# Six banks for the early squares, spreads at earlier slots, and the last row block's chain placed first behind the last square

**Trace summary.** How to read it: one execution, slowest core, us unless ns; L and a number is a source line. 1 busy time by engine, 2 the same in 40 slices (tenths; PEclk the granted TensorE clock), 3 DMA queues, 4 the chain that set the end, 5 groups by cost and what they waited for, 6 DMA issues and landing times.

```text
span 1146.6 us, 14187 instructions
## 1 busy us (share of the span) xinstructions
PE 995.1 (87%) x5306; PEld 481.6 (42%) x5306; DVE 805.4 (70%) x1704; ACT 424.7 (37%) x633; POOL 196.7 (17%) x173
## 2 busy tenths in 40 slices
PE   5999799985999896989999999899898988676095
PEld 3334345432444342434444445344444443334075
DVE  6787999479921997677577665468577777855936
ACT  5573201010000100456664463156564544564130
POOL 2352000000000332113121221022131211321000
PEclk7899999997999998999999999999999998565569
DMA  6484513402024240404040212231040100004900
GB/s 210 167 232 148 150 37 110 110 1 74 1 74 92 85 122 10 115 1 115 1 91 25 46 70 46 70 65 51 1 115 1 40 3 1 6 1 187 398 1 20
DMA packets 88196, 88.70 MB, mean 77 GB/s; under 512 B 76672, under 2 KB 76864, under 8 KB 81984
## 3 DMA queue, kind: packets, MB, share of 16 engines
q1 hardware_dynamic: 86080, 85.70, 25.6%
q0 software_dynamic: 2048, 2.10, 0.7%
HBM read 53.71 MB, written 18.35 MB: 63 GB/s over the span
## 4 chain that ended last, share of the span: by engine, by line
PE 59%; DVE 24%; issue 9%; ACT 3%; DMA 2%; POOL 2%; DVEq 0%; SPq 0%; ACTq 0%; POOLq 0%
PE psum L1234 12%; PE psum L1235 12%; PE psum L1236 12%; DVE xaug L829 3%; PE psum L1433 2%; PE psum L1283 2%; PE psum L1430 2%; PE psum L1282 2%; DMA arena<-xw_scratch,idx 2%; DVE sm L684 2%; DVE vals L858 2%; DVE idx L865 2%; DVE arena L792 2%; POOL arena L467 1%; PE psum L1263 1%
## 5 line engine op out<-in xcount | busy, mean ns | idle before, releaser
L1234 PE MATMUL psum<-Rhi,arena 128*128 128x512 f16 x960 | 369.7, 385 | 39.1 <-DVE arena L786 39.1
L1235 PE MATMUL psum<-Rlo,arena 128*128 128x512 f16 x960 | 369.3, 385 | 0.0
L1236 PE MATMUL psum<-Rhi,arena 128*128 128x512 f16 x960 | 368.5, 384 | 0.0
L1234 PEld LDWEIGHTS psum<-Rhi,arena 128*128 128x128 f16 x960 | 94.9, 99 | 157.9 <-issue 32.6
L1236 PEld LDWEIGHTS psum<-Rhi,arena 128*128 128x128 f16 x960 | 95.1, 99 | 116.7 <-issue 6.1
L1235 PEld LDWEIGHTS psum<-Rlo,arena 128*128 128x128 f16 x960 | 95.0, 99 | 112.0 <-issue 14.0
L467 POOL DMA_INDIRECT arena<-xw_scratch,idx x64 | 63.5, 993 | 349.8 <-DVE idx L865 303.3
L472 POOL TENSOR_TENSOR arena<-arena 128x512 f32<-128x512 f32 (+3 forms) x40 | 46.4, 1159 | 221.6 <-DVE arena L1028 221.6
L476 POOL TENSOR_TENSOR arena<-arena 128x512 f32<-128x512 f32 (+3 forms) x40 | 45.3, 1133 | 220.1 <-ACT arena L603 220.0
L497 ACT ACTIVATE sm<-sm 128x1 f32<-128x1 f32 (+4 forms) x24 | 4.9, 206 | 199.1 <-DVEq L667 199.1
L829 DVE CUSTOM_DVE_ANT_0 xaug<-Rhi,arena 128x2048 bf16<-128x2048 f16 x32 | 73.2, 2288 | 4.8 <-ACT arena L504 4.0
(11 more groups left out here) (263 smaller groups left out, 1588.4 us busy)
## 6 DMA issues: line engine op xcount, KB each, us to landing
arena<-in_adj_dram SPq DMA_DIRECT2D x32, 1024.0 KB, 6.4
rt_scratch<-arena SPq DMA_DIRECT2D x16, 1024.0 KB, 8.7
Rhi<-rt_scratch SPq DMA_DIRECT2D x16, 512.0 KB, 14.4
Rlo<-rt_scratch SPq DMA_DIRECT2D x16, 512.0 KB, 14.9
arena<-xw_scratch,idx POOLq DMA_INDIRECT x64, 3.5
arena<-in_x_dram SPq DMA_DIRECT2D x1, 512.0 KB, 4.3
xb_scratch<-arena SPq DMA_DIRECT2D x1, 512.0 KB, 3.9
xw_scratch<-arena SPq DMA_DIRECT2D x1, 512.0 KB, 7.9
```

The costliest lines, as they stand in the source:

```text
L1234: mm(o[:, :], hi, Rhi[:, k, cs], start=(k == 0), stop=False)
L1235: mm(o[:, :], hi, Rlo[:, k, cs], start=False, stop=False)
L1236: ins = mm(o[:, :], lo, Rhi[:, k, cs], start=False, stop=(k == NB - 1))
```

**Old kernel.**

| what | value |
|---|---|
| time, median of 3 runs | 1151.11 us (1150.08 to 1152.32) |
| the profiled execution | 1148.53 us, span 1146.6 us |
| PE busy | 995.1 us, 87% |
| DVE busy | 805.4 us, 70% |
| ACT busy | 424.7 us, 37% |
| POOL busy | 196.7 us, 17% |
| chain that ended last, by engine | PE 59%, DVE 24%, issue 9% |

**Task.**

```python
# layer 2: A is normalised, squared, normalised again; the 4 largest of each row are kept
S = _laplacian(A)            # A * dinv[:, None] * dinv[None, :]
S = _poly(S, theta)          # I + t0 * S + t1 * S @ S
S = _laplacian(S)
rank = jnp.argsort(jnp.argsort(-S, axis=-1), axis=-1)
S = S * jnp.where(rank < k, 1.0, 0.0)
x = (S @ x) @ W.T + b
...
# layer 3: hyperbolic distances of all pairs of nodes, weighed by sigmoid attention and adj
adj_att = jax.nn.sigmoid(left[:, None] + right[None, :] + b_att[0]) * adj
x_local = logmap(x[:, None, :], x[None, :, :], c)
support_t = jnp.einsum('ij,ijd->id', adj_att, x_local)
return proj(expmap(x, support_t, c), c)
```

**Change tried.** The chunks of row blocks 0 to 6 go round six banks, instead of two at a time. The transposes of x1 and the product x1 W use banks 6 and 7, which the spreads also use, and wait for the copies out of them. The spreads' second set stands two slots earlier (54), the third ten slots earlier (88). The first node group has row blocks 0 to 4 instead of 0 to 5 and is turned at slot 127 instead of 128; [6, 7] is split, so that there are nine groups instead of eight. Behind the last square, `maxima` and `positions` of row block 15 stand at slot 256 ahead of the units' work, its gather first in slot 257, its weighting at 258, its turn at slot 263 instead of 266, and so its four units start at 264 to 273 (slots 8 to 17 counted from 256). The SyncE queue has the load of row block 6 ahead of the turn of 7, and the load of 5 behind that turn.

```diff
-        groups = [[0, 1, 2, 3, 4, 5], [6, 7], [8, 9], [10, 11], [12], [13], [14], [15]]
+        groups = [[0, 1, 2, 3, 4], [5, 6], [7], [8, 9], [10, 11], [12], [13], [14], [15]]
-        FIRST_SLOT = 125
-        FIRST_TURN = 128
+        FIRST_SLOT = 126
+        FIRST_TURN = 127
-        turn_slot = [FIRST_TURN] + [16 * (ms[-1] + 1) + LAG for ms in groups[1:]]
+        turn_slot = [FIRST_TURN, 133] + [16 * (ms[-1] + 1) + LAG for ms in groups[2:-1]] + [16 * NB + 7]
...
-        top_order = [0, 3, 1, 2, 6, 4, 5] + list(range(7, NB))
+        top_order = [0, 3, 1, 2, 4, 6, 5] + list(range(7, NB))
         def square_bank(m, c):
-            if m == 0:
-                return c
-            if m == 1:
-                return 4 + c % 2
-            if m == 5:
-                return 2 + c
-            return c % 2
+            return (NC * m + c) % 6 if m < 7 else c % 2
...
@@ sync
-            for m in range(5, 8):
+            for m in range(5, 7):
                 turn(m)
                 store_turned(m)
             sp.wait_ge(products_done, 1)
             sp.dma_start(x2, xb_dram.rearrange("(b p) d -> p b d", p=P)).then_inc(x2_loaded, 16)
             load_row(6)
+            turn(7)
             load_row(5)
+            store_turned(7)
@@ gpsimd
             for t in range(FIRST_SLOT, END_SLOT):
+                if t == 16 * NB + 1:
+                    gather(NB - 1)
                 if piece(t, 3) is not None:
                     difference(piece(t, 3))
...
-                if t % 16 == 2 and t // 16 - 1 < NB:
+                if t % 16 == 2 and t // 16 < NB:
                     gather(t // 16 - 1)
@@ vector
-            early_folds = [{1: [(0, 0), (0, 1), (0, 2), (0, 3)], 2: [(1, 0)], 4: [(1, 1)], 6: [(1, 2)], 8: [(1, 3)], 10: [(2, 0)],
-                            12: [(2, 1)], 15: [(2, 2)]},
-                           {1: [(3, 1)], 6: [(3, 2)], 8: [(3, 3)], 10: [(4, 0)], 12: [(4, 1)], 15: [(4, 2)]}]
+            early_folds = [{1: [(0, 0), (0, 1), (0, 2), (0, 3)], 5: [(1, 0), (1, 1)], 9: [(1, 2), (1, 3)], 13: [(2, 0), (2, 1)]},
+                           {1: [(2, 2), (2, 3)], 4: [(3, 0), (3, 1)], 9: [(3, 2), (3, 3)], 13: [(4, 0), (4, 1)]}]
             times_r(0, V["u1"])
-            fold(2, 3)
-            fold(3, 0)
             diag(1, V["u1"])
             times_r(1, V["v2"])
...
             diag(2, V["cvec"])
+            fold(4, 2)
             fold(4, 3)
...
             weighted(0)
-            fold(6, 0)
-            fold(6, 1)
             top(1)
             weighted(3)
             for c in range(NC):
                 fold(5, c)
-            fold(6, 2)
+            fold(6, 0)
+            fold(6, 1)
             top(2)
             weighted(1)
+            fold(6, 2)
+            top(4)
+            weighted(2)
             fold(6, 3)
             top(6)
-            weighted(2)
-            top(4)
+            weighted(4)
             operand_ones(nat_low)
             operand_ones(nat_first)
+            top(5)
             weighted(6)
+            node_terms(0, 0)
             fold(7, 0)
-            top(5)
-            weighted(4)
-            weighted(5)
-            node_terms(0, 0)
+            node_terms(0, 1)
             fold(7, 1)
-            for k in range(1, 4):
-                node_terms(0, k)
+            node_terms(0, 2)
+            node_terms(0, 3)
...
             for t in range(FIRST_SLOT, END_SLOT):
+                m = t // 16
+                if t == FIRST_SLOT:
+                    weighted(5)
+                    fold(7, 2)
+                    for c in range(NC - 1):
+                        scale(7, c)
+                elif t % 16 == 0 and m - 1 < NB:
+                    fold(m - 1, NC - 1)
+                    scale(m - 1, NC - 1)
+                    maxima(m - 1)
+                    if m == NB:
+                        positions(m - 1)
+                elif t % 16 == 1 and m < NB:
+                    positions(m - 1)
                 for k in range(4):
                     if node_phase(t, k) is not None:
                         node_terms(node_phase(t, k), k)
...
-                if t % 16 == 0 and m - 1 < NB:
-                    fold(m - 1, NC - 1)
-                    scale(m - 1, NC - 1)
-                    maxima(m - 1)
-                elif t % 16 == 1 and m - 1 < NB:
-                    positions(m - 1)
-                elif t % 16 == 5 and m - 1 < NB:
+                if t == 16 * NB + 2 or t % 16 == 5 and m < NB:
                     weighted(m - 1)
@@ tensor
-                        if at in ((1, 0, 1), (3, 2, 0), (6, 0, 2)):
+                        if at in ((1, 0, 1), (3, 1, 2), (5, 2, 0)):
                             for q in range(2):
-                                spread(NC * (1, 3, 6).index(m) + q)
-                        if at in ((1, 0, 2), (3, 2, 1), (6, 0, 3)):
+                                spread(NC * (1, 3, 5).index(m) + q)
+                        if at in ((1, 0, 2), (3, 1, 3), (5, 2, 1)):
                             for q in range(2, NC):
-                                spread(NC * (1, 3, 6).index(m) + q)
+                                spread(NC * (1, 3, 5).index(m) + q)
```

More of the change, by code:

```diff
@@ L235, in slice_of @@
             return slice(groups[g][0], groups[g][-1] + 1)
-        fold_order = [(m, c) for m in range(5) for c in range(NC)] + [(6, 0), (6, 1)] + [(5, c) for c in range(NC)] + [
-            (6, 2), (6, 3)] + [(m, c) for m in range(7, NB) for c in range(NC)]
+        fold_order = [(m, c) for m in range(NB) for c in range(NC)]
         folded_at = {mc: i + 1 for i, mc in enumerate(fold_order)}
@@ L538, in _ @@
                 act.wait_ge(x1_turned, q + 1)
-                nc.scalar.copy(x1T[:, q * CW:(q + 1) * CW], bank[2 + q % 2][0:D, :]).then_inc(x1T_out, 1)
+                nc.scalar.copy(x1T[:, q * CW:(q + 1) * CW], bank[6 + q % 2][0:D, :]).then_inc(x1T_out, 1)
             for h in range(2):
                 act.wait_ge(xw_ready, h + 1)
-                nc.scalar.copy(nat_x[:, HALF[h], :], bank[4 + h][:, :].rearrange("p (b d) -> p b d", b=8)).then_inc(xw_out, 1)
+                nc.scalar.copy(nat_x[:, HALF[h], :], bank[6 + h][:, :].rearrange("p (b d) -> p b d", b=8)).then_inc(xw_out, 1)
             scale_row(3)
@@ L924, in node_terms @@
                 xb = x2[:, bl, :]
-                tb = tb_first if g == 0 else tb_low[:, 0:nb, :]
-                nat = nat_first if g == 0 else nat_low[:, 0:nb, :, :]
+                tb = tb_first[:, 0:nb, :] if g == 0 else tb_low[:, 0:nb, :]
+                nat = (nat_first if g == 0 else nat_low)[:, 0:nb, :, :]
                 hi, lo = nat[:, :, 0, :], nat[:, :, 1, :]
@@ L1087, in _ @@
                     add_sums(piece(t, 7), 0)
-                m = t // 16
-                if t % 16 == 0 and m - 1 < NB:
-                    fold(m - 1, NC - 1)
-                    scale(m - 1, NC - 1)
-                    maxima(m - 1)
-                elif t % 16 == 1 and m - 1 < NB:
-                    positions(m - 1)
-                elif t % 16 == 5 and m - 1 < NB:
+                if t == 16 * NB + 2 or t % 16 == 5 and m < NB:
                     weighted(m - 1)
@@ L1104, in _ @@
                     fold(m, 2)
-                    if m == 7:
-                        scale(m, 0)
-                        scale(m, 1)
                     scale(m, 2)
@@ L1212, in spread @@
                     pe.wait_ge(vector_out, n - 1)
+                if n == NC:
+                    pe.wait_ge(xw_out, 2)
                 mm(bank[6 + n % 2][:, :], ones[:, :], diag_tile[n % 2], start=True, stop=True).then_inc(spread_ready, 1)
@@ L1304, in turn_x1 @@
                     pe.wait_ge(x1_ready, 1)
-                    pe.wait_ge(square_folded, folded_at[0, 3])
+                    pe.wait_ge(wT_out, 2)
+                    pe.wait_ge(vector_out, NC)
                 if q >= 2:
@@ L1308, in turn_x1 @@
                 for j in range(BPC):
-                    ins = nc.tensor.transpose(bank[2 + q % 2][0:D, j * P:(j + 1) * P], nat_y[:, BPC * q + j, :], identf[:, :])
+                    ins = nc.tensor.transpose(bank[6 + q % 2][0:D, j * P:(j + 1) * P], nat_y[:, BPC * q + j, :], identf[:, :])
                 ins.then_inc(x1_turned, 1)
@@ L1315, in x1_times_w @@
                 pe.wait_ge(wT_out, 2)
-                pe.wait_ge(square_folded, folded_at[1, 3])
                 for j in range(8):
                     i = 8 * h + j
-                    ins = mm(bank[4 + h][:, j * D:(j + 1) * D], x1T[:, i * P:(i + 1) * P], wlT[:, :], start=True, stop=True)
+                    ins = mm(bank[6 + h][:, j * D:(j + 1) * D], x1T[:, i * P:(i + 1) * P], wlT[:, :], start=True, stop=True)
                 ins.then_inc(xw_ready, 1)
@@ L1353, in turn_operands @@
                 if g == 0:
-                    pe.wait_ge(square_folded, folded_at[5, 3])
+                    pe.wait_ge(square_folded, folded_at[6, 3])
                     pe.wait_ge(xw_out, 2)
```

**Estimate beforehand.** TensorE was taken to bound rows 1 to 7 once its waits went, giving 39 - 7 - 3 + 3 = 32 us; with 6 us in the tail, 1151.1 - 32 - 6 = 1113 us, range 1100 to 1128 us.

**Effect.** The edit saved 2.9% of the run time.

| what | before | after |
|---|---|---|
| time, median | 1151.07 us (4 runs, 1150.08 to 1152.32) | 1117.68 us (4 runs, 1114.89 to 1119.44) |
| ratio to before | | 0.9712, 95% interval 0.9697 to 0.9728 |
| the profiled execution | 1148.53 us, span 1146.6 us | 1117.96 us, span 1115.9 us |
| PE busy | 995.1 us, 87% | 993.4 us, 89% |
| DVE busy | 805.4 us, 70% | 809.5 us, 73% |

What follows compares the result with a forecast made beforehand.

Steps and rivals of the forecast that it cites:

- VectorE has its second diagonals at 311 us instead of 364.6 us, and its chain follows: Rows 1 to 7: earlier spread gives VectorE its second diagonals at about 311 us; chain ending at 462.4 us follows, freeing TensorE.
- 39 us of stands, less 7 us of new ones, and 3 us of clock: Squares of rows 1 to 7: at most 39.1 us of TensorE waits return, 7 us lost to new waits, 3 us clock gain.
- 3 us for a ninth group of node terms: Slots 129 to 138, where VectorE gets full: one more group of node terms costs 3 us.
- the middle stays: Slots 139 to 255 are full of TensorE work and keep their time.
- 6 us in the tail: Behind the last square: positions and gather about 7 us earlier, turn 6 to 8 us earlier, taken as 6 us gain.

**Why the prediction was right, and which of its terms were not.**

The prediction was a faster kernel, 1113 us, with a range of 1100 to 1128 us; measured were 1117.7 us against 1151.1 us, ratio 0.9712 (0.9697 to 0.9728). The direction and the main mechanism were right. Each of the four terms judged below was off by 4 to 8 us, and the total came out within 5 us in part by luck. (A stand is time in which an engine waits before an instruction; the lead is how much earlier the changed kernel reaches the same square.)

**The main cause.** In row blocks 1 to 7 TensorE and VectorE no longer hold each other up. In the kernel before, TensorE stood 38.8 us there for banks that were not yet folded, while VectorE stood up to 42.3 us at a time for a spread that TensorE had queued behind its squares. With six banks and the spreads moved forward TensorE stands 2.4 us. Both parts are needed: with the third set of spreads put back ten slots the kernel took 1132.5 us and TensorE stood 18.0 us again; with four banks instead of six it took 1144.1 us and stood 27.4 us. A third part is the new order of VectorE's own work: 10.0 of the 38.8 us were one stand before the last chunk of row block 7, which has the same two banks in both kernels, while the prediction put all of the stands down to the banks of the blocks ahead of it. That stand came back in neither of these two runs, and in the changed kernel the two folds ahead of it are 5.9 us apart instead of 20.7 us. This order was not put back alone.

**The step "VectorE has its second diagonals at 311 us instead of 364.6 us, and its chain follows"**: right. They started at 310.8 us, and VectorE's chain of top-four searches and first node terms ended at 410.5 us instead of 462.4 us.

**The step "39 us of stands, less 7 us of new ones, and 3 us of clock"**: right in kind, too small by 8 us (35 us forecast, 43.1 us measured). From the first square of row block 1 to the first of row block 8 TensorE's idle time fell from 39.1 to 2.7 us, so 36.4 us came back, not 32. And its busy time for the same squares fell from 317.1 to 310.4 us, 6.7 us and not 3, as the mean granted clock of the stretch rose from 0.95 to 0.99. The changed kernel had begun the stretch 0.8 us late, so it left it with a lead of 42.3 us. Four of the five stands of the kernel before were paid for twice: once while TensorE waited, and again while the next 8 to 12 matmuls came 0.43 us apart instead of 0.216 us; 39 gaps of that length in the stretch became 9. The Trainium skill, "TensorE: Matmul & The Clock Gate", section "Part 1: The HAM clock gate", says the same of the two levels: the gate sends half of the pulses, 1.2 GHz, to an array that has been idle and 2.4 GHz to a busy one. This case's trace agrees: 0.43 us is twice 0.216 us.

**The step "3 us for a ninth group of node terms"**: too small. TensorE waited 7.5 us at the turn of the group of row blocks 5 and 6, the squares of row block 8 took 68.6 us where they had taken 61.0 us, and 7.6 us of the lead went. Between the maxima of blocks 7 and 8 VectorE's busy time rose from 41.4 to 49.6 us and TensorE's idle time from 5.0 to 12.4 us. The sizes match, but they alone don't prove the cause. What the runs show is that moving the turn of row block 7 sixteen slots later did not help: the time was 1117.0 us against 1117.1 us unaltered, with 4.5 us won in one row block and 6.2 us lost in the next. That speaks for a cost that each group brings with it, VectorE's chain of small instructions with TensorE's turn behind it, but it is not shown that the ninth group makes the whole loss: a kernel with eight groups and the new banks was not run.

**The step "the middle stays"**: wrong. Of the lead of 34.7 us at slot 144, 29.5 us were left at slot 240, and 3.7 of these 5.2 us went in row block 14. The prediction took the diff's moved lines for a matter of the tail, but the fold and the maxima went to the front of their slot for every row block from 7 on. In slot 224 VectorE so idled 4.2 us for the last square of row block 13 ahead of the weighting of a unit (a piece of the pair distances) that was ready, TensorE stood 2.1 us for that weighting, and its matmuls ran at the low clock behind it. With the fold and maxima of blocks 7 to 14 back behind the units' work the squares of row block 14 took 66.7 us again, as before, instead of 70.4 us, and the kernel took 1114.1 us against 1117.7 us; the intervals of these two times touch. (Between the maxima of blocks 13 and 14 the loss looks like 6.0 us, as these maxima themselves moved within their slots.)

**The step "6 us in the tail"**: the mechanism was right and its worth too large. The node terms of block 15 were ready 33.9 us behind the start of the last square matmul instead of 40.7 us, within the 6 to 8 us that were expected. But from there to the transposes of the sums the tail took 92.0 us instead of 93.7 us; with the tail's order put back it took 94.0 us. The traces show where the rest went: in the kernel before, the second unit of block 15 started 5.6 us behind the first, in the changed one 7.9 us, and the next two 10.9 and 10.2 us behind instead of 10.3 and 9.5 us. The last unit of block 14 still had work to do when the turn came: TensorE's logit matmuls of that unit, which had started 6.6 us ahead of the turn, at 996.8 us, now started 5.8 us behind it, at 973.9 us, between the first two units of block 15.

**The sum.** Forecast: 32 + 6 = 38 us. In the two profiled executions: 42.3 us up to the end of row block 7, less 7.6 us in block 8, less 5.2 us in the blocks behind it, and 1.7 us more in the tail: 31.1 us at the transposes and 30.7 us in the span, and 33.4 us by the medians of all runs. The total came out near because an error of 7 us in one direction (42.3 us instead of 35) stood against three of 4 to 5 us in the other: 7.6 us instead of 3, 5.2 us instead of none, and 1.7 us instead of 6. That they offset each other was luck.

**What to carry to other kernels.**

Where two engines that run in program order each have a long wait for the other, look for the pair of waits and cure both: here more buffers without the earlier issue left 18.0 us of the stands, and the earlier issue with four buffers instead of six left 27.4 us. A stand of TensorE can cost more than its length, so count the low clock behind it. When a block of instructions is moved within a shared loop, list every turn of the loop in which it now comes ahead of something that was ready; and of what is won at one point of a tail, count only what the next unfinished work lets through. When two timelines are compared by a mark, take one that the change did not move: by the maxima the loss in row block 14 read as 6.0 us, by the squares it was 3.7 us.

**What the runs showed of the hardware that I had not expected.**

In the changed kernel even a stand of 2.08 us was followed by low clock: two f32 matmuls of 512 columns took 1.97 us where the same pair took 1.02 us in the run with the maxima put back, and the four f16 matmuls behind them came 0.41 to 0.43 us apart. In the window from 800.4 to 808.0 us the granted clock was 0.79.

```profile
800.40:808.00 7.60, 5.52 (x17) 1.86 (x16) 7.51 (x10) 3.10 (x6) 1.26 (x1) 0.79 0.70 131
```

The length of the stand alone did not decide it. In the kernel before, a longer stand of 3.03 us at slot 60 was not followed by slow matmuls; those behind it came 0.216 us apart:

```profile
248.89 0.39 PE L1234 MATMUL psum<-Rhi,arena 128*128 128x512 f16 x1 [3.03 <-DVE arena L786]
```

Variation from run to run was larger than the early ones showed: the unaltered changed kernel ran from 1111.5 to 1119.8 us in its second set. Effects of 3 us in this kernel are seen in the intervals of a trace sooner than in the times.
